# VectorE alone weights the experts' silu, and the shared block leads the second half of the tokens

## What was changed

The input is loaded by one DMA instead of four on two queues. SyncE stores the queries' split before the second line of embeddings. GpSimd starts on the queries when VectorE has made the first of them, and makes the reciprocal roots of the first half between pieces of the second weight split. Two tiles' transposes are moved by VectorE instead of ScalarE, and a run of warming matmuls has 5 rather than 7. In the expert stage VectorE multiplies silu by the gate weights straight from PSUM; ScalarE's copy and GpSimd's product are gone, and ScalarE takes one of the two copies of the transposed gate weights. The second half begins with the shared expert.

```diff
-ALSO_ACT = (47, 49, 57, 59, 61)
+ALSO_ACT = (47, 49, 59)
-WARM = (3, 5, 1, 1, 2, 7)
+WARM = (3, 5, 1, 1, 2, 5)
...
         def spread_blocks(m):
 
-            return min(m, HALVES * BLOCKS)
+            return m - m // NB
 
         def block_of(m):
 
-            n, k = m // NB, m % NB
-            return n, (k if n == 0 else (k + 1) % NB)
+            return m // NB, m % NB
...
-            for t in (0, 1):
-                sp.dma_start(x_in[:, t, :], x_v[:, t, :]).then_inc(s_x[t], 16)
+            sp.dma_start(x_in[:, :, :], x_v).then_inc(s_x, 16)
...
-            store_line(1, LEFT)
             sp.wait_ge(s_ql, 2)
             stack(0, q_stack, q_split, (0, 0, 1), slice(P, SEQ), s_qrest)
+            store_line(1, LEFT)
             load_toeplitz(1, LEFT, s_toepl)
...
-            pool.wait_ge(s_qst, 1)
+            pool.wait_ge(s_qc0, 1)
...
-            split_weights(0, s_w1)
-            split_weights(1, s_w3)
-            def weighted_silu(m):
-
-                n, a = spread_blocks(m), buffer(m)
-                pool.wait_ge(s_silu, m + 1)
-                pool.wait_ge(s_cc, n)
-                pool.tensor_tensor(out=act1[:, a, :], in0=act1[:, a, :], in1=c_sb[:, n % NA13, :],
-                                   op=ALU.mult).then_inc(s_g, 1)
-
+            split_weights(0, s_w1, range(PIECES))
+            split_weights(1, s_w3, range(2))
             rstd(1, blocks(0), 1)
+            split_weights(1, s_w3, range(2, 4))
             rstd(2, blocks(0), 1)
+            split_weights(1, s_w3, range(4, PIECES))
             reciprocals_by_query(1)
-            for m in range(HALVES * NB):
-                if block_of(m)[1]:
-                    weighted_silu(m)
...
-                V.tensor_copy(cwT_hl[0:CW_HI, half(n)], CW[n][0:CW_HI, 0:HN])
-                V.tensor_copy(cwT[CW_HI:CW_ROWS, half(n)], CW[n][CW_HI:CW_ROWS, 0:HN]).then_inc(s_cwt, 1)
+                V.tensor_copy(cwT_hl[0:CW_HI, half(n)], CW[n][0:CW_HI, 0:HN]).then_inc(s_cwt, 1)
...
                 k, a, last = block_of(m)[1], buffer(m), last_in(m)
+                dve.wait_ge(s_silu, m + 1)
                 if k:
-                    dve.wait_ge(s_g, spread_blocks(m))
-                else:
-                    dve.wait_ge(s_silu, m + 1)
+                    n = spread_blocks(m)
+                    dve.wait_ge(s_c, n)
+                    V.scalar_tensor_tensor(act1[:, a, :], C[n % 2][:, 0:HN], 1.0 / CW_SCALE, act1[:, a, :], ALU.mult,
+                                           ALU.mult).then_inc(s_g, 1)
+                    dve.wait_ge(s_g, n)
...
-            for t in (2, 3):
-                act.dma_start(x_in[:, t, :], x_v[:, t, :]).then_inc(s_x[t], 16)
...
+            def weightsT(n):
+
+                act.wait_ge(s_cwp, n + 1)
+                A.activation(cwT[CW_HI:CW_ROWS, half(n)], CW[n][CW_HI:CW_ROWS, 0:HN], ACT.Copy).then_inc(s_cwb, 1)
...
                 if spread_blocks(m) > 2:
-                    pe.wait_ge(s_cc, spread_blocks(m) - 2)
+                    pe.wait_ge(s_g, spread_blocks(m) - 2)
```

More of the change, by code:

```diff
@@ L202, in program @@
             .rearrange("p (s k n) -> p s k n", s=2, k=2)
-        c_sb = probsT[:, 0, 0:NA13 * HN // P, :].rearrange("p (a t) n -> p a (t n)", a=NA13)
         scratch = probsT[:, 1, :, :].rearrange("p a b -> p (a b)")
@@ L225, in program @@
         CW_HI, CW_ROWS = 2 * EXPERTS, 3 * EXPERTS
-        s_x = [sem(f"x_loaded{t}") for t in range(NT)]
+        s_x = sem("x_loaded")
         s_wqk = sem("query_key_weights_loaded")
@@ L311, in program @@
         s_cwt = sem("gate_weightsT_ready")
+        s_cwb = sem("gate_weightsT_for_biases")
         s_w13 = sem("expert_weights_split")
@@ L316, in program @@
         s_silu = sem("silu_ready")
-        s_cc = sem("expert_weights_moved")
         s_g = sem("silu_weighted")
@@ L509, in left_keys, with split_weights @@
                 pool.tensor_tensor(out=lo, in0=keys_full, in1=hi, op=ALU.subtract).then_inc(s_kc, 1)
-            def split_weights(n, loaded):
+            def split_weights(n, loaded, pieces):
                 pool.wait_ge(loaded, 32)
-                for piece in range(PIECES):
+                for piece in pieces:
                     at = slice(piece * NB // PIECES, (piece + 1) * NB // PIECES)
@@ L519, in split_weights @@
                                               op=ALU.subtract)
-                last.then_inc(s_w13, 1)
+                if piece == PIECES - 1:
+                    last.then_inc(s_w13, 1)
             def reciprocals_by_query(n):
@@ L554, in _ @@
             reciprocals_by_query(0)
-            split_weights(0, s_w1)
-            split_weights(1, s_w3)
-            def weighted_silu(m):
-                n, a = spread_blocks(m), buffer(m)
-                pool.wait_ge(s_silu, m + 1)
-                pool.wait_ge(s_cc, n)
-                pool.tensor_tensor(out=act1[:, a, :], in0=act1[:, a, :], in1=c_sb[:, n % NA13, :],
-                                   op=ALU.mult).then_inc(s_g, 1)
+            split_weights(0, s_w1, range(PIECES))
+            split_weights(1, s_w3, range(2))
             rstd(1, blocks(0), 1)
+            split_weights(1, s_w3, range(2, 4))
             rstd(2, blocks(0), 1)
+            split_weights(1, s_w3, range(4, PIECES))
             reciprocals_by_query(1)
-            for m in range(HALVES * NB):
-                if block_of(m)[1]:
-                    weighted_silu(m)
[L571 to L577, removed]
+            for n in (1, 2):
+                rstd(n, blocks(1), 2)
+            for n in range(HALVES):
+                rstd(3, blocks(n), n + 1)
         @block.vector
@@ L596, in then, with statistics @@
                 dve.wait_ge(s_dve, value)
-            def statistics(n, src, at, loaded=None):
+            def statistics(n, src, at):
                 nt = at.stop - at.start
                 for t in range(nt):
-                    if loaded:
-                        dve.wait_ge(loaded[t], 16)
                     last = V.bn_stats(six[:, at.start + t, :], src[:, t, :])
@@ L645, in _ @@
             core = slice(LINE_CORE, LINE_CORE + REL)
-            for _ in statistics(0, x_in[:, :, :], everything, s_x):
+            dve.wait_ge(s_x, 16)
+            for _ in statistics(0, x_in[:, :, :], everything):
                 pass
@@ L1018, in silu @@
                 A.activation(act1[:, a, :], A13[a][:, 0:HN], ACT.Silu, bias=bias).then_inc(s_silu, 1)
[L1020 to L1028, removed]
             for t in range(TILES + LAG):
@@ L1054, in _ @@
                 silu(m)
-                if block_of(m)[1]:
-                    take_weights(m)
+                if m == 0:
+                    weightsT(0)
+                if m == BY["weightsT"]:
+                    weightsT(1)
                 if m == BY["normedT_out"]:
@@ L1283, in expert_weights @@
                     pe.wait_ge(s_cwt, n + 1)
+                    pe.wait_ge(s_cwb, n + 1)
                 if spread_blocks(m) > 2:
-                    pe.wait_ge(s_cc, spread_blocks(m) - 2)
+                    pe.wait_ge(s_g, spread_blocks(m) - 2)
                 M(C[spread_blocks(m) % 2][:, 0:HN], bc_sel[:, 2 * k - 2:2 * k, :].rearrange("p e f -> p (e f)"),
@@ L1295, in expert_out @@
                 if first:
-                    pe.wait_ge(s_cwt, n + 1)
                     for t in range(HT):
```

## The program it belongs to

```python
x = x + layernorm(attention(layernorm(x)))     # 16 heads of 8, relative position embeddings clipped at 127
x = x + layernorm(ffn(layernorm(x)))

def ffn(xf):
    scores = softmax(xf @ gw + gb)             # 32 experts in 8 groups of 4
    # a group's score is the sum of its best two; the best 4 groups stay, and of these the best 4 experts
    cw = zeros.at[token, indices].add(weights)
    for e in experts:                          # each 128 -> 64 -> 128
        h = silu(xf @ w1[e] + b1[e]) * (xf @ w3[e] + b3[e])
        y = y + cw[:, e] * (h @ w2[e] + b2[e])
    z = silu(xf @ sw1 + sb1) * (xf @ sw3 + sb3) @ sw2 + sb2     # shared expert, inner size 128
    return y + z
```

## Where the time went without the edit

| what | before |
|---|---|
| time, median of 3 (lowest to highest) | 167.83 us (167.27 to 171.09) |
| profiled execution: its own time, its span | 166.43 us, 164.7 us |
| spans of the 8 cores | 161.7 to 164.7 us |
| busy: TensorE, VectorE, ScalarE, GpSimd | 148.6, 112.8, 107.6, 85.3 us |
| chain that ended last: TensorE, GpSimd, DMA, VectorE, ScalarE | 44%, 18%, 10%, 10%, 6% |
| granted TensorE clock, per core | 0.991 to 1.000 |

### One profiled run, no edit

The page is one execution under the profiler, slowest core; times in us unless marked ns, Lnnn a source line. Parts: engine busy times, 40 slices in busy tenths (PEclk is TensorE's granted clock), DMA queues, the critical chain, the costliest instruction groups (busy, mean ns, idle before and its releaser), DMA issues.

```text
span 164.7 us, 4492 instructions; the slowest of 8 cores (161.7 to 164.7 us)
## 1 busy us (share of the span) xinstructions
PE 148.6 (90%) x1704; PEld 111.9 (68%) x1704; DVE 112.8 (69%) x297; ACT 107.6 (65%) x271; POOL 85.3 (52%) x116
## 2 busy tenths in 40 slices
PE   4699898999999999999995999899999779999980
PEld 3677366676567676677673776677978559989970
DVE  2559989688646786577777779646885996455443
ACT  2337599787665868467794899904679655676620
POOL 5279359699992739700993000103661634575521
PEclk9999999999999999999999999999999999999999
DMA  3101132005579100058000000000000000001001
GB/s 73 26 6 50 56 96 68 6 0 167 128 148 241 28 4 0 4 119 157 0 0 4 0 0 6 0 4 4 0 2 4 0 0 0 0 6 32 0 0 32
DMA packets 7086, 6.05 MB, mean 37 GB/s; under 512 B 787, under 2 KB 6426, under 8 KB 7066
## 3 DMA queue, kind: packets, MB, share of 16 engines
q1 hardware_dynamic: 6400, 5.51, 13.7%
q10 hardware_dynamic: 666, 0.27, 0.8%
HBM read 5.01 MB, written 0.77 MB: 35 GB/s over the span
## 4 chain that ended last, share of the span: by engine, by line
PE 44%; POOL 18%; DMA 10%; DVE 10%; issue 7%; ACT 6%; SPq 2%; ACTq 1%; POOLq 1%; DVEq 0%
POOL w_lo L518 6%; PE T L1068 6%; PE O L1227 6%; DMA w<-in_L_ffn_w 5%; PE S L1200 4%; POOL w_hi L516 3%; PE S L1191 3%; PE S L1272 3%; PE S L1274 3%; PE S L1273 3%; POOL qc L485 2%; PE O L1302 2%; POOL qp L495 2%; PE T L1302 2%; DMA rel_sb<-in_L_attn_rel_table 2%
## 5 line engine op out<-in xcount | busy, mean ns | idle before, releaser
L719 DVE TENSOR_REDUCE neg_max<-S 128x1 f32<-128x512 f32 x64 | 41.1, 684 | 16.9 <-PE S L1200 16.6
L980 ACT ACTIVATE probs<-S,neg_max 128x512 f32<-128x512 f32 x64 | 43.5, 691 | 5.0 <-DVE neg_max L719 4.8
L562 POOL TENSOR_TENSOR act<-act,probsT 128x256 f32<-128x256 f32 x32 | 23.1, 728 | 24.8 <-ACT probsT L1028 24.7
L1068 PE MATMUL T<-ident,probs 128*128 128x128 f32 x256 | 33.4, 273 | 0.9 <-ACT probsT L988 0.9
L988 ACT ACTIVATE probsT<-T 128x512 f32<-128x512 f32 x37 | 21.8, 604 | 16.3 <-PE T L1068 16.3
L1068 PEld LDWEIGHTS T<-ident,probs 128*128 128x128 f32 x256 | 28.9, 141 | 2.3 <-ACT probs L980 0.9
L836 DVE SCALAR_TENSOR_TENSOR h_sb<-S,late_cols,act 128x256 f32<-128x256 f32 x30 | 14.3, 481 | 13.1 <-POOL act L562 11.9
L1191 PE MATMUL S<-k_stack,qc 96*32 96x512 f16 x256 | 20.2, 382 | 0.8 <-ACT probs L980 0.6
L1018 ACT ACTIVATE act<-S,late_cols 128x256 f32<-128x256 f32 x30 | 14.3, 477 | 9.0 <-PE S L1274 8.9
L1227 PE MATMUL O<-probsT,v_pad 128*32 128x128 f32 x512 | 19.8, 278 | 0.2 <-ACT v_pad L1045 0.2
L1200 PE MATMUL S<-toep,qp 128*128 128x136 f16 (+31 forms) x128 | 19.8, 277 | 0.0
(11 more groups left out here) (203 smaller groups left out, 236.4 us busy)
## 6 DMA issues: line engine op xcount, KB each, us to landing
toep<-embedding_lines_dram SPq DMA_DIRECT2D x2, 192.0 KB
k_stack<-splits_dram SPq DMA_DIRECT2D x3, 128.0 KB, 2.7
q_stack<-splits_dram SPq DMA_DIRECT2D x3, 96.0 KB, 2.3
splits_dram<-h_sb SPq DMA_DIRECT2D x1, 256.0 KB, 2.0
out_dram<-xn SPq DMA_DIRECT2D x2, 128.0 KB, 1.9
splits_dram<-act SPq DMA_DIRECT2D x1, 192.0 KB, 2.3
x_in<-in_L_attn_x ACTq DMA_DIRECT2D x2, 64.0 KB, 3.1
x_in<-in_L_attn_x SPq DMA_DIRECT2D x2, 64.0 KB, 2.9
```

The costliest lines, as they stand in the source:

```text
L562: pool.tensor_tensor(out=act1[:, a, :], in0=act1[:, a, :], in1=c_sb[:, n % NA13, :], op=ALU.mult).then_inc(s_g, 1)
L719: V.tensor_reduce(neg_max[:, t:t + 1], S[t % NS][:, :], AX, ALU.max, negate=True).then_inc(s_m, 1)
L980: A.activation(probs[:, t % NE, :], S[t % NS][:, :], ACT.Exp, bias=neg_max[:, t:t + 1], accum_out=sums[:, t:t + 1]).then_inc(s_e, 1)
L1068: last = pe.transpose(bank[:, t * P:(t + 1) * P], src[:, t, :], ident[:, :])
```

## On the chip

The kernel now needs 3.7% less time.

The kernel after takes 161.79 us (median of 5 runs, 161.75 to 162.02), the kernel before 167.83 us (167.27 to 171.09). The ratio is 0.963, with a 95% interval of 0.957 to 0.969: 3.7% faster, which is 6.2 us by the ratio and 6.0 us by the medians. The profiled execution after took 162.02 us, and its slowest core spans 160.3 us. Every ratio here leaves out the executions that lie more than 1.5% above the fastest of their kernel, or in which one die is slower than the other at a lower clock; the medians hold all.

What follows compares the result with a forecast made beforehand. TensorE was taken as busy nearly all the time, with VectorE tight before the expert stage's second half. The terms +2.4 +1.0 -0.5 -1.2 -0.9 summed to +0.8 us, giving 168.6 us, range 165.0 to 172.0.

Steps and rivals of the forecast that it cites:

- The expert stage's first half: Expert stage, first half of the tokens: VectorE's 16 added weightings and waits, less regained speed and filled idle time, +2.4 us.
- operations that GpSimd slows: Expert stage, first half: VectorE runs slowly while GpSimd works; six such places give back about 3.8 us.
- The second half: Expert stage, second half: VectorE has room, but the first half's output work and a last block with a weighting cost +1.0 us.
- the shared block first: Expert stage, second half of the tokens: beginning with the shared block takes 0.5 us off.
- The reciprocal root: Attention: the root no longer stands behind GpSimd's whole weight split, so VectorE's 1.73 us wait mostly goes, -1.2 us.
- The start: Kernel start: embeddings' load no longer behind two input loads, and the query store ahead of the line store, -0.9 us.
- The way to the other side: Rival: GpSimd's contention worth more than six places, shorter block latency, so the expert stage's first half costs nothing: 166.2 us.

## Afterwards

### Why the prediction was wrong

The prediction said 168.6 us (165.0 to 172.0), within 2%. The kernel after takes 161.79 us, against 167.83: 3.7% faster, below the range.

**The main cause.** The change took away waits in attention's start and slow operations of VectorE in the expert stage. With only the start changed (one input DMA, the queries' store first, GpSimd's queries earlier, a shorter warming) the kernel before took 3.2 us less; with only the expert stage changed, 2.1 us less; with only the reciprocal roots made between pieces of GpSimd's weight split, 1.1 us less. Together 6.2 us. Taken back from the finished kernel the roots count for more than alone: with the whole split ahead of them again it took 164.8 us, 3.0 more. With GpSimd kept busy beside the expert blocks it took 164.9 us, 3.1 more. In both, TensorE's granted clock also fell on some cores, behind stretches in which it had waited: to 0.50 over 90 to 95 us in the first.

**The expert stage's first half, forecast +2.4 us: wrong, it was -1.0, on every core.** This step is where the sign was lost. The forecast let VectorE's work grow by 4.9 us (16 weightings of 0.48 us and 1 us of waits for its own result, less 3.8 us from operations that GpSimd slows) and took 2.5 us of idle time off. The last two were right: the slowed operations (norms, residual, selection steps) took 6.5 us together before and 2.6 after, and VectorE's idle time in the stretch fell by 2.4 us. The growth was the mis-sized term: VectorE's busy time grew by 1.5 us, not 4.9. Only 15 weightings fall into the stretch, at 0.42 us each, 6.3 us. The slowed operations give back 4.0, and one copy of 0.4 us, which the sum left out, went to ScalarE. That leaves 1.9 us, 0.4 more than was measured: operations in a row overlap by up to 0.08 us, so that two back to back need less than the sum of their means. The wait for the own result was 0.03 us each and not 0.06. So 1.5 - 2.4 makes the stage about 1.0 us shorter.

**What GpSimd costs VectorE.** That VectorE is slow beside GpSimd was seen and sized in the prediction, and the chip bears it out: a pair of normalisations takes 0.60 us alone and 1.42 us beside it, a pair of selection steps 0.36 and 1.25 to 1.39 us. GpSimd's products on data that nobody waits for lengthened the first half by 2.5 us at an unchanged clock. The Trainium skill, SBUF — State Buffer, section "SBUF: two separate sides", says that VectorE and GpSimd share one pair of ports as an exclusive lock for the whole instruction, when VectorE's operation is in a two-port mode or has two SBUF inputs. The traces agree in that these operations get slower only beside GpSimd, while the weighting, with one input in PSUM and one in SBUF, took 419 ns with and without GpSimd at work.

**The second half, forecast +1.0 us, and -0.5 for the shared block first: both wrong.** From the second copy of gate weights to the end 28.1 us became 27.6. VectorE had room, as forecast (3.38 us of 5 while TensorE stays full). With the shared block last again the same stretch takes 27.1 to 27.2 us. So all else saves 0.9 us there where 1.0 more was forecast, and the shared block first costs 0.3 to 0.4 us where 0.5 less was forecast.

**The reciprocal root, forecast -1.2 us: right in kind, and 1.1 us alone, but more in the finished kernel, for a reason the prediction didn't have.** It read one core. Before, each of the eight cores ended 86.4 us after its second weight load had landed, at 75.3 to 78.3 us, and the slowest landing made the time. With the roots moved alone each core ended 80.3 to 80.4 us after the start of its own norm of the attention output, against 81.0 on the slowest core before. Put back into the finished kernel, the old order costs 3.0 us: in its profile the three cores with the longest waits for the load (9.5 to 9.6 us) ended at 162.9 to 164.5 us, the other five at 158.4 to 160.5 us. On the slowest of them TensorE first waited 2.08 us, then had half its clock for most of 10 us, which cost 3.8 us against a core of the same run whose clock stayed. Without the fallen clock the three would have ended at most 1.1 us later than the slowest core of the kernel after (an estimate from their landings and the 85.2 us that the other five needed from theirs). The Trainium skill, TensorE: Matmul & The Clock Gate, section "What's actually happening", says that a monitor sets TensorE's clock by how busy the engine has been recently, to one of two levels. The trace agrees as to the levels and the order of events: 0.50 after a stretch with 2.92 us busy of 5. But with only the start changed, one core was busy 2.92 us of the same 5 and kept 1.00, while another with 3.52 fell to 0.50. The prediction had no term for the clock.

**The start, forecast -0.9 us: right in kind, too small.** The embeddings' load was issued 0.92 us earlier, as forecast, and landed in 2.49 us instead of 3.55 with fewer loads ahead of it. The queries' store came a further 1.0 us forward, of which slower transfers took back 0.6. At the scores that wait for it the gain is 2.39 us, and everything behind, the weight loads too, moved with it. Changed alone, it was worth 3.2 us (1.7 to 4.7).

**No term for the two tiles' transposes.** The prediction gave the move of two tiles' transposes to VectorE nothing. It wasn't run alone. From the second norms to the first gate weights the kernels that have it need 0.4 us more than the same stretch without it.

**The way to the other side, 166.2 us,** counted on a contention worth more and a shorter path per block. It said that the expert stage's first half would cost nothing, and left the rest as forecast. The stage did more than that, it gave 1.0 us, but the contention was about as large as the prediction had it (4.0 us for 3.8). Of what this way missed too, about half lay in the expert stage (2.1 us less alone, for 0.5 more) and half in the start and the roots (4.3 us less alone, for 2.1).

**What stays open.** The parts alone have intervals of 1.5 to 3 us, so their order is not certain between the expert stage and the start. Which of the four edits at the start brings how much wasn't tried. A wait of 2.1 us also stands in the profile of the kernel before, with a clock of 1.00 throughout. What decides whether the clock falls after such a wait was not found. That the wider scatter of the kernel before (166.4 to 170.5 us in 19 runs) comes from such falls is only argued: no profile of it with a fall was taken. But two other kernels with the old order of split and roots have one in their profile, each on one core: to 0.50 over 90 to 95 us with only the start changed, to 0.73 with only the expert stage changed.

### What to carry to other kernels

Before sizing a wait, read it on all cores: if every core ends at a fixed distance from the landing of a transfer, the time is that of the latest landing, and an operation on the path must not be queued behind work that waits for it. When work moves from GpSimd to VectorE, take off what VectorE gets back, and take the added time from the spacing of starts in the timeline, not from a mean duration. A wait of TensorE can cost more than its length where the granted clock falls behind it (3.8 us here, behind a wait of 2.08), so look at the clock of the slow cores window by window.

### What the runs showed of the hardware

- The granted clock halved after a single wait of 2.08 us (busy 2.92 of 5 us), and stood at 0.50 and 0.54 over 90 to 95 and 95 to 100 us although TensorE was then busy without a gap, at 5.00 of 5 us. It also halved after a wait of 1.48 us (3.52 of 5), and elsewhere stayed at 1.00 after one of 2.08 us (2.92 of 5).
- GpSimd's products on unrelated data slowed VectorE's scans as well: the pair on 8 elements took 0.72 us, for 0.24 in the kernel after, where GpSimd is idle there.
- One DMA of 256 KB for the input landed in 3.3 us, where four of 64 KB on two queues had taken 2.9 to 3.1 us each, and the embeddings' load behind them 3.55 us for 2.49.
